# Perceiver, attention and expert layers on 8 cores: order of the work around a top-k search, film gate as a row, FFN bias as a column, weights in two packs

## The chip, the cores and the metric

The kernel runs on the 8 cores of one Trainium2 chip. Each core takes 2 of the 16 samples (`BC = 2`, 32 tokens each, so `TOK = 64` rows) and runs the same program; nothing passes between cores. The metric is device time in microseconds, that of the slowest core.

## The reference, cut to what matters

Three layers, each on a layer norm of `x` and added to `x`. The first is the one that the change touches most:

```python
Q, K = x_text @ Wq, x_vision @ Wk                    # 4 heads of 32; x_vision is 512 x 96
topv, topi = top_k(Q K^T / sqrt(32), 32)             # the 32 largest of 512, per head and token
attn_mean = scatter(softmax(topv)).mean(heads)
c_t = attn_mean @ (x_vision @ Wv) * text_mask
scale_in, shift_in = split(c_t @ W_film_in + b_film_in)
x = layernorm(x_text) * g + b
x = x * (1 + mod_gate * scale_in) + mod_gate * shift_in
y = s4d(x)                                           # causal convolution, 32 taps from a sum over 64 complex states
y = y * (1 + mod_gate * scale_out) + mod_gate * shift_out
xt = x_text + y
h = gelu(layernorm(xt) @ W1 + b1) @ W2 + b2          # 512 hidden
out = layernorm(xt + h)
```

The second layer is one small attention with clamps to half precision. The third is 8 experts of 512 hidden units, gated, with the two best per token chosen.

## The kernel before, in words

Everything is written out by hand for five engines; each has its own program, and semaphores join them. There are no loops over tiles: one core's whole work is one pass. An engine takes its instructions strictly in program order, so a wait of one holds all that stand behind it.

**Loads.** SyncE issues all transfers on one queue in this order: `query`, `first`, mask, `small`, the two halves of `ctxT`, `token`, the film bias row, tmask, `wpack` (all small weights in one), `const`, `row0`, `ctxG`, `rows`, then the expert weights `wg`, `wu`, `wd`. `token` holds `x` and the constant matrices of the Fourier transform.

**Search.** TensorE makes q (L762), the head-split keys' product (L765) and the scores of the two samples (L771), 128 rows (head and token) by 512 each. VectorE finds the 32 largest in four rounds: MAX8 (`largest`, L496) and MATCH_REPLACE8 (`strike`, L500) for each sample, 16 steps counted in the semaphore `search_step`. What was struck is marked, and `prob` (L527) keeps the exponentials of the marked places. Between the first maximum and the second, VectorE also rounds phases (L505) and finishes the layer norm's variance (L509 to L511); ahead of the first maximum it waits for `token` and takes the statistics (L483, L489), a rounding (L485) and a reciprocal (L487).

**Kernel of the convolution.** ScalarE, GpSimd and VectorE make the 32 taps of `K` beside the search: magnitudes by Exp, phases by Sin, powers `Z`, and `Pb` for the first four taps. The rest are products `Z * Pb` summed over the states: 18 taps on VectorE (L540), 10 with products on GpSimd (L1235) and sums on ScalarE (L1088). The four first taps are summed on ScalarE (L1082).

**Film.** `prob` is multiplied by the head mask `headsel` (L814), its result copied (`attnT`), multiplied by `ctxG` (L823), copied (`uT`, with a row of ones for the bias) and multiplied by `wvf` (L827 for the input film, L836 for the output film). `wvf` is Wv times the film weights scaled by `mod_gate` (`wfg`, L1048, L796); its bias row is scaled on ScalarE (L1020). Then `xf` (L552, L553), the forward transform (L838), the taps' transform (L841), their product `spec` (L563) and the inverse (L849).

**FFN.** `b1` and the product of `w1` with `b_ffn` are added by matmuls into the accumulators, long ahead (`bias_hidden`, L777 and L778, in two lots); the hidden units lie in two PSUM banks of two chunks of 64 columns, and GELU (L1110) takes one bank at a time.

**Keep-warm.** `keep_warm(n)` (L732) is n matmuls of constants on TensorE; `pulse(name, value, n)` waits for a semaphore first. They stand in TensorE's program order between the real matmuls.

Of the kernel before, what the change touches and what calls it, by code (L numbers as in the profile page):

```python
# [77 lines left out]
WARM = {"start": 23, "xcT": 8, "q": 12, "qk": 13, "scores": 14}  # L78
# [29 lines left out]
SMALL, NSMALL = pack({"s4": 4 * NS, "log_dt": 1, "powers": NP_, "D_skip": 1, "mod_gate": 1, "g_in": 1, "g_ffn": 1, "b_ffn": 1,  # L108
                      "in_norm": 1, "out_norm": 1})
CONST, NCONST = pack({"ident": P, "sel": T, "stacked": TOK, "inverse": 2 * TOK, "halves": 2})  # L110
TOKEN, NTOKEN = pack({"x": D, "replicate": BC * P, "forward": P, "taps": 2 * P})
WEIGHT, NWEIGHT = pack({"wfilm": 4 * D, "wvT": DV, "w1": HID, "sq": 4 * D, "wout": D, "w2": HC * D, "wrT": E})
ROW0, NROW0 = pack({"b1": HID, "bq": D, "bk": D, "bv": D})
# [3 lines left out]
def shape_constants():  # L117
# [25 lines left out]
        "halves": np.kron(np.eye(2), np.ones((TOK, 1))),  # L143
        "replicate": replicate.reshape(TOK, BC * P),
# [7 lines left out]
def perceiver_layer(nc, ap):  # L152
    with ExitStack() as ctx:
# [17 lines left out]
        ps_hid = [ps_att, ps_set]  # L171
# [3 lines left out]
        ps_tokens = ps_score[0]  # L175
        ps_base = ps_film
# [5 lines left out]
        const = sb("const", [P, NCONST])  # L182
        token = sb("token", [TOK, NTOKEN])
        wpack = sb("wpack", [P, NWEIGHT])
        row0 = sb("row0", [1, NROW0])
# [5 lines left out]
        wvf = sb("wvf", [DV + 1, 4 * D])  # L191
# [11 lines left out]
        x, forward = (token[:, TOKEN[n]] for n in ("x", "forward"))  # L203
        replicate = token[:, TOKEN["replicate"]].rearrange("p (b r) -> p b r", b=BC)
        taps = token[0:T, TOKEN["taps"]].rearrange("p (i f) -> p i f", i=2)
        wfilm, wvT, w1, sq, wout, wrT = (wpack[:, WEIGHT[n]] for n in ("wfilm", "wvT", "w1", "sq", "wout", "wrT"))
        sq = sq.rearrange("p (i d) -> p i d", i=4)
        w2 = wpack[:, WEIGHT["w2"]].rearrange("p (k d) -> p k d", k=HC)
        enorm = rows[:, ROWS["enorm"]].rearrange("p (j d) -> p j d", j=PAIRS)
        ident_tok = const[0:TOK, 0:TOK]  # L210

# [6 lines left out]
        def first_row(name):  # L218
# [5 lines left out]
        wfg = sb("wfg", [D, 4 * D])  # L224
# [4 lines left out]
        diag_in = sb("diag_in", [D, D])  # L229

# [3 lines left out]
        halfneg = sb("halfneg", [P, 2])  # L234

# [16 lines left out]
        uT = sb("uT", [DV + 1, TOK])  # L252
# [98 lines left out]
        half_sin = sb("half_sin", [P, NP_, NS])  # L351
# [18 lines left out]
            "in_query in_first in_small in_ctx0 in_ctx1 in_mask in_tmask in_token in_const in_w in_ctxg in_rows in_row0 in_bfilm "  # L370
            "in_wg in_wu in_wd ones_set mask_ready tmask_ready "
            "xcT_ready xcT_sb q_ready qbd_ready qk_ready qk_sb score_ready "
            "rep_ready scale_ready negmax_ready search_step den_ready exp_ready prob_ready rden_ready selmask_ready headsel_ready attn_ready attnT_sb u_ready uT_sb "
            "var_in_ready rs_in_ready negmean_ready shift0_ready xt0_ready diag_in_ready xg_ready xnb_ready xb_ready film_in_ready film_out_ready film_sb xtF_ready "
# [7 lines left out]
            "s4_dt s4_dta s4_turn s4_kfr s4_kround s4_kang s4_mag s4_half s4_cs s4_squares s4_abs s4_inv s4_G s4_Gb s4_Z s4_P s4_base s4_terms s4_sums s4_first s4_skip s4_K s4_KT s4_KT_sb s4_KF XF_sb "  # L382
            "w2sum_ready w2mean_ready w2c_ready wfg_ready wvf_ready wvf_sb winc_ready winc_sb won_sb "
            "dve_step pool_step"
# [6 lines left out]
        def _(sp):  # L391
# [6 lines left out]
            load(small[:], "small", "in_small")  # L398
# [3 lines left out]
            load(wvf[DV:DV + 1, :], "bfilm", "in_bfilm")  # L402
            load(tmask_u8[:], "tmask", "in_tmask")
            load(wpack[:], "wpack", "in_w")
            load(const[:], "const", "in_const")
            load(row0[:], "row0", "in_row0")
            load(ctxG[:], "ctxG", "in_ctxg")
            load(rows[:], "rows", "in_rows")
# [315 lines left out]
        def _(pe):  # L724
# [56 lines left out]
            for i in range(1, 4):  # L781
                pulse("search_step", i, PULSE)
# [550 lines left out]
```

## Time and profile before

| | us |
|---|---|
| median of 3 runs (lowest, highest) | 66.28 (66.12, 66.38) |
| the profiled execution | 66.27 |
| its span, slowest core (all cores) | 64.2 (63.0 to 64.2) |
| TensorE busy | 57.4 |
| VectorE busy | 42.5 |
| ScalarE busy | 38.2 |
| GpSimd busy | 23.3 |

The span runs from the first to the last instruction of a core; what the time has beyond it lies ahead and behind. TensorE's share is large because the keep-warm matmuls count as busy, so it does not show what sets the end; the chain and the timelines do. The page cuts the span into 40 slices of 1.6 us. In its line of the granted TensorE clock every slice reads 9 (90% of full speed or more) except the last, which reads 5. The DMA engines are busy from the second slice to the twenty-first, that is until about 34 us, with all 9.6 MB that the core loads.

### The profile page before, as it was taken

What the parts mean: (1) busy time and instruction counts of PE and PEld (TensorE: products, weight loads), DVE (VectorE), ACT (ScalarE), POOL (GpSimd) and SP (SyncE); (2) the same over time, 40 slices, a digit from 0 to 9 for tenths busy, and PEclk for the clock granted to TensorE, in tenths of its full rate; (3) what the DMA queues carried; (4) which work ended last, traced back from release to release, by engine and by line L of the source; (5) the groups of instructions that cost most, each with busy time, mean ns of one, the idle gap of its engine ahead of it and who ended that gap; (6) DMA issues with size and microseconds to landing.
All of it is one profiled execution on the core that took longest, in us unless ns stands there. A gap on an engine that the chain in (4) does not pass through costs nothing.

```text
span 64.2 us, 1499 instructions; the slowest of 8 cores (63.0 to 64.2 us)
## 1 busy us (share of the span) xinstructions
PE 57.4 (89%) x525; PEld 41.0 (64%) x525; DVE 42.5 (66%) x177; ACT 38.2 (59%) x129; POOL 23.3 (36%) x36
## 2 busy tenths in 40 slices
PE   5999697599999999999999999999999999987420
PEld 5988426398868899957668867776324553774310
DVE  4209519999999999564467681547399577976330
ACT  5319948899999998665901911036434358946300
POOL 1006717999999996000841037000300003030000
PEclk9999999999999999999999999999999999999995
DMA  0699659999998999999982000000000000000000
GB/s 0 141 119 207 109 191 405 272 327 341 373 390 296 347 316 327 337 327 316 357 347 112 0 10 0 0 0 0 0 0 0 0 0 0 5 0 10 0 0 20
DMA packets 1981, 9.64 MB, mean 150 GB/s; under 512 B 371, under 2 KB 948, under 8 KB 1462
## 3 DMA queue, kind: packets, MB, share of 16 engines
q1 hardware_dynamic: 1974, 9.55, 47.2%
q8 instruction: 4, 0.07, 0.4%
q14 instruction: 3, 0.02, 0.1%
HBM read 9.51 MB, written 0.03 MB: 149 GB/s over the span
## 4 chain that ended last, share of the span: by engine, by line
PE 66%; DVE 11%; DMA 9%; SPq 4%; issue 3%; ACT 2%; DVEq 0%
PE ps_film L732 12%; DMA token<-in_token 9%; PE ps_y L732 7%; PE ps_score L926 6%; PE ps_y L943 3%; PE ps L732 3%; PE ps_score L814 3%; PE ps_film L926 3%; SPq L393 2%; PE ps_q L823 2%; DVE top L496 2%; PE ps_y L873 2%; PE ps L796 1%; PE ps L926 1%; PE ps_q L747 1%
## 5 line engine op out<-in xcount | busy, mean ns | idle before, releaser
L732 PE MATMUL ps_film<-const-bfloat16-1.0 128*128 128x128 bf16 x179 | 16.1, 237 | 1.9 <-DVE top L496 1.0
L732 PEld LDWEIGHTS ps_film<-const-bfloat16-1.0 128*128 128x128 bf16 x179 | 12.2, 108 | 4.9 <-issue 1.8
L991 ACT ACT_TABLE_LOAD x6 | 7.7, 1283 | 0.8 <-PEq L1326 0.7
L732 PE MATMUL ps_y<-const-bfloat16-1.0 128*128 128x128 bf16 x74 | 5.5, 221 | 0.0
L732 PEld LDWEIGHTS ps_y<-const-bfloat16-1.0 128*128 128x128 bf16 x74 | 4.7, 102 | 1.2 <-issue 1.2
L1175 POOL TENSOR_TENSOR rsz<-msz,halfneg 128x1 f32<-128x1 f32 x2 | 1.1, 550 | 10.2 <-ACT junk L1137 10.2
L926 PE MATMUL ps_score<-wg,hT 128*64 128x512 f32 x16 | 4.3, 618 | 0.1
L650 DVE SCALAR_TENSOR_TENSOR sg<-th,ps_score 128x512 f32<-128x512 f32 x4 | 2.8, 688 | 2.4 <-ACT th L1127 2.4
L1127 ACT ACTIVATE th<-ps_score,rhalf 128x512 f32<-128x512 f32 x4 | 2.7, 684 | 2.4 <-PE ps_score L926 1.4
L500 DVE MATCH_REPLACE8 R<-top,R 128x512 f32<-128x512 f32 x6 | 4.0, 670 | 0.0
L540 DVE SCALAR_TENSOR_TENSOR terms<-Z,ps_film 128x128 f32<-128x128 f32 x18 | 3.9, 279 | 0.0
L496 DVE MAX8 top<-R 128x8 f32<-128x512 f32 x6 | 3.8, 672 | 0.0
L1175 POOL TENSOR_TENSOR rs<-vare,halfneg 64x1 f32<-64x1 f32 x3 | 1.6, 547 | 5.0 <-DVE squared L587 4.1
L1235 POOL TENSOR_TENSOR terms<-Z,Pb 128x512 f32<-128x512 f32 (+1 forms) x4 | 3.4, 862 | 0.2
L1203 POOL TENSOR_TENSOR Z<-cs,mag 128x512 f32<-128x512 f32 (+1 forms) x3 | 3.3, 1088 | 0.0
L1088 ACT ACTIVATE terms<-terms 128x128 f32<-128x128 f32 x10 | 2.9, 297 | 0.0
L771 PE MATMUL ps_score<-ctxT,qk 97*128 97x512 f32 x4 | 2.2, 637 | 0.5 <-DMA ctxT<-in_ctxT 0.5
L1175 POOL TENSOR_TENSOR rhalf<-qms,halfneg 128x1 f32<-128x1 f32 x1 | 0.6, 568 | 5.4 <-DVE qms L641 5.4
L943 PEld LDWEIGHTS ps_y<-wd,prT 128*64 128x64 f32 x32 | 1.8, 137 | 1.0 <-issue 1.0
L1241 POOL TENSOR_TENSOR xtF<-xt,film_out 64x128 f32<-64x128 f32 x1 | 0.4, 446 | 5.4 <-ACT xt L1104 5.4
L1180 POOL TENSOR_TENSOR ca<-small 128x256 f32<-128x256 f32 x1 | 0.7, 731 | 4.4 <-DMA small<-in_small 4.4
L943 PE MATMUL ps_y<-wd,prT 128*64 128x128 f32 x32 | 2.1, 275 | 0.2 <-DVE zw L661 0.2
(281 smaller groups left out, 137.0 us busy)
## 6 DMA issues: line engine op xcount, KB each, us to landing
wg<-in_wg SPq DMA_DIRECT2D x1, 2048.0 KB, 16.4
wu<-in_wu SPq DMA_DIRECT2D x1, 2048.0 KB, 22.0
wd<-in_wd SPq DMA_DIRECT2D x1, 2048.0 KB, 26.9
wpack<-in_wpack SPq DMA_DIRECT2D x1, 1140.0 KB, 9.2
rows<-in_rows SPq DMA_DIRECT2D x1, 516.0 KB, 11.2
ctxT<-in_ctxT SPq DMA_DIRECT2D x2, 192.0 KB, 5.3
ctxG<-in_ctxG SPq DMA_DIRECT2D x1, 384.0 KB, 8.9
token<-in_token SPq DMA_DIRECT2D x1, 192.0 KB, 5.9
```

The source lines that it names most:

```text
L496: v.max(top[:, b, r * LANES:(r + 1) * LANES], src).then_inc(s["search_step"], 1)
L500: v.match_replace(R[:, b, :], top[:, b, r * LANES:(r + 1) * LANES], src, TAKEN).then_inc(s["search_step"], 1)
L540: last = v.scalar_tensor_tensor(terms[:, tap, :], Z[:, slot(i)].rearrange("p c n -> p (c n)"), 1.0, ps_base[:, b * 2 * NS:(b + 1) * 2 * NS ...
L650: return mark(v.scalar_tensor_tensor(sg[:, j % 2, :], th[:, j % 2, :], 1.0, ps_gate[j % 2][:, :], ALU.add, ALU.mult))
L732: mm(idle[:, 0:P], unit, unit, start=True, stop=True)
L926: last = mm(ps[j % 2][i * TOK:(i + 1) * TOK, :], hT[:, 0, :], w[:, 2 * j + i, :], start=True, stop=True)
L943: last = mm(ps_z[j % 2][i * TOK:(i + 1) * TOK, 0:D], prT[:, j % 2, c, i * TOK:(i + 1) * TOK], wd[:, 2 * j + i, c, :], start=(c == 0), stop ...
L991: a(nothing[:, n:n + 1], ones[:, 0:1], func)
L1088: a(terms[:, tap, :], terms[:, tap, :], ACT.Copy, accum_out=K[:, tap:tap + 1]).then_inc(s["s4_sums"], 1)
L1175: g.tensor_tensor(dst, src, halfneg[0:dst.shape[0], 0:dst.shape[1]], ALU.pow).then_inc(s[done], 1)
L1203: return g.tensor_tensor(Z[:, part.start + 1:part.stop + 1], cs[:, part], mag[:, part, :].unsqueeze(2).broadcast_to([P, k, 2, NS]), ALU.mult)
L1235: g.tensor_tensor(terms[:, i * BASE + part[0]:i * BASE + part[1], :], z, Pb[:, part[0]:part[1]].rearrange("p b c n -> p b (c n)"), ALU.mul ...
```

## The change: what it does

- `x` is a tensor of its own. It and `small` are issued by ScalarE on its own queue; SyncE's order is `query`, `first`, mask, `ctxT` twice, `token`, film rows, tmask, `const`, `wpack`, `row0`, `ctxG`, `wlater`, `rows`, and the expert weights. `wlater` holds W2, W_out and the router's weights, which `wpack` loses.
- The statistics of the first layer norm stand ahead of the mask on VectorE. The high phases are rounded on ScalarE by adding and subtracting a constant. The low rounding stands ahead of the first score's wait, the reciprocal behind the second maximum. ScalarE gets the cosine as Sin of a quarter turn less the absolute phase in place of a squared half sine, and makes all ten magnitudes at once ahead of the Sin table; the high phases' Sin comes later, behind the head masks' preparation.
- `mod_gate` is no longer multiplied into the weights (`wfg` is gone). It scales `uT` as it is copied, and stands in a row of `uT` beside the bias row; a second row holds the ones for 1 + scale. Both rows come by transfer (`film`).
- `b1` and `w1` times `b_ffn` are summed on TensorE into one column a chunk, copied by ScalarE, and added by GELU as its bias. The hidden chunks lie in four banks, and GELU takes four instructions.
- The first four taps are summed by one reduction on VectorE; the reciprocal of the denominators is split by sample.
- TensorE's order: film_out directly behind film_in, ahead of the transposition of `K`; the product `spec` and the inverse are split in two by bank; keep-warm counts and their places change.

The core of the diff:

```diff
-WARM = {"start": 23, "xcT": 8, "q": 12, "qk": 13, "scores": 14}
+WARM = {"start": 23, "xcT": 10, "q": 12, "qk": 10, "scores": 14}
...
-        ps_hid = [ps_att, ps_set]
+        ps_hid = [ps_att, ps_y, ps_score[1], ps_w]
...
-            load(small[:], "small", "in_small")
             sp.dma_start(ctxT[0:DV, 0], ap["ctxT"][:, 0]).then_inc(s["in_ctx0"], 16)
             sp.dma_start(ctxT[0:DV, 1], ap["ctxT"][:, 1]).then_inc(s["in_ctx1"], 16)
...
+            dve.wait_ge(s["in_x"], 16)
+            step(v.bn_stats(stat[:, 0, :], x[:]))
+            step(v.bn_aggr(mv[:, 0, :], stat[:, 0, :]))
+            v.tensor_scalar(var_in[:, 0:1], mv[:, 0, 1:2], LN_EPS, None, ALU.add)
+            v.tensor_scalar(var_in[:, 1:2], mv[:, 0, 1:2], 1.0 + LN_EPS, LN_EPS ** 2, ALU.mult, ALU.add).then_inc(s["var_in_ready"], 1)
+            v.tensor_scalar(negmean[:], mv[:, 0, 0:1], -1.0, None, ALU.mult).then_inc(s["negmean_ready"], 1)
...
-            dve.wait_ge(s["in_token"], 16)
-            counted = mark(v.bn_stats(stat[:, 0, :], x))
-            need(angles)
-            v.tensor_scalar(kround[:, low, :], kfr[:, low, :], ROUNDER, -ROUNDER, ALU.add, ALU.add).then_inc(s["s4_kround"], 1)
-            dve.wait_ge(s["s4_abs"], 1)
-            v.reciprocal(inv[:, 1, :], inv[:, 0, :]).then_inc(s["s4_inv"], 1)
-            need(counted)
-            known = mark(v.bn_aggr(mv[:, 0, :], stat[:, 0, :]))
...
+            need(angles)
+            v.tensor_scalar(kround[:, low, :], kfr[:, low, :], ROUNDER, -ROUNDER, ALU.add, ALU.add).then_inc(s["s4_kround"], 1)
             dve.wait_ge(s["score_ready"], 1)
             largest(0, 0, ps_score[0][:, :])
-            dve.wait_ge(s["s4_kfr"], 1)
-            v.tensor_scalar(kround[:, high, :], kfr[:, high, :], ROUNDER, -ROUNDER, ALU.add, ALU.add).then_inc(s["s4_kround"], 1)
-
-
-            need(known)
-            v.tensor_scalar(var_in[:, 0:1], mv[:, 0, 1:2], LN_EPS, None, ALU.add)
-            v.tensor_scalar(var_in[:, 1:2], mv[:, 0, 1:2], 1.0 + LN_EPS, LN_EPS ** 2, ALU.mult, ALU.add).then_inc(s["var_in_ready"], 1)
-            v.tensor_scalar(negmean[:], mv[:, 0, 0:1], -1.0, None, ALU.mult).then_inc(s["negmean_ready"], 1)
             dve.wait_ge(s["score_ready"], 2)
             largest(1, 0, ps_score[1][:, :])
+            dve.wait_ge(s["s4_abs"], 1)
+            v.reciprocal(inv[:, 1, :], inv[:, 0, :]).then_inc(s["s4_inv"], 1)
             strike(0, 0, ps_score[0][:, :])
             strike(1, 0, ps_score[1][:, :])
             for r in range(1, ROUNDS):
...
             probabilities(0)
-            dve.wait_ge(s["den_ready"], BC)
-            v.reciprocal(rden[:], den[:]).then_inc(s["rden_ready"], 1)
+            inverted(0)
             strike(1, ROUNDS - 1, R[:, 1, :])
+            inverted(1)
...
+            real = ps_base[:, :].rearrange("p (b c n) -> p b c n", b=BASE, c=2)[:, :, 0, :]
+            v.tensor_reduce(K[:, 0:BASE], real, AX_X, ALU.add).then_inc(s["s4_first"], 1)
...
+            pulse("search_step", found_at(0, 0), PULSE)
+            pe.wait_ge(s["in_token"], 16)
...
-            for i in range(4, 7):
+            for i in range(2, 5):
+                pulse("search_step", i, PULSE + 2)
+            for i in range(5, 9):
                 pulse("search_step", i, PULSE)
             pe.wait_ge(s["in_w"], 16)
-            mm(ps_y[:, 0:D], center, sq[:, 3, :], start=True, stop=True).then_inc(s["winc_ready"], 1)
-            pulse("search_step", 7, PULSE)
-            pe.wait_ge(s["in_row0"], 16)
-            bias_hidden(0)
-            pulse("search_step", 8, PULSE)
-            pe.wait_ge(s["wfg_ready"], 1)
-            mm(ps_set[0:DV, :], wvT, wfg[:], start=True, stop=True).then_inc(s["wvf_ready"], 1)
+            mm(ps_w[:, 2 * D:3 * D], center, sq[:, 3, :], start=True, stop=True).then_inc(s["winc_ready"], 1)
+            mm(ps_set[0:DV, :], wvT, wfilm, start=True, stop=True).then_inc(s["wvf_ready"], 1)
+            column = ps_w[:, 3 * D:3 * D + HC]
+            pe.wait_ge(s["in_const"], 16)
+            mm(column, ident, col("b1"), start=True, stop=False)
+            for k in range(HC):
+                last = mm(column[:, k:k + 1], w1[:, k * P:(k + 1) * P], col("b_ffn"), start=False, stop=(k == HC - 1))
+            last.then_inc(s["bias_ready"], 1)
...
+            spare = ps_q[:, 3 * P:]
+            pe.wait_ge(s["scale_ready"], 2)
+            keep_warm(PULSE, spare)
+            for i in range(11, 15):
...
+            keep_warm(4, spare)
+            pulse("search_step", 15, PULSE + 1, spare)
+            pulse("prob_ready", 1, PULSE, spare)
...
+            keep_warm(8, ps_set)
             pe.wait_ge(s["uT_sb"], 1)
-            mm(ps_fin[0:TOK, 0:2 * D], uT[:], wvf[:, 0:2 * D], start=True, stop=True).then_inc(s["film_in_ready"], 1)
-
-
...
-            mm(ps_fout[0:TOK, 0:2 * D], uT[:], wvf[:, 2 * D:], start=True, stop=True).then_inc(s["film_out_ready"], 1)
             pe.wait_ge(s["xf_ready"], 1)
             mm(ps_w[:, 0:D], forward, xf[:, 1, :], start=True, stop=True).then_inc(s["spec_ready"], 1)
             pe.wait_ge(s["s4_KT_sb"], 1)
             for i in range(2):
-                last = mm(ps_fin[:, (2 + i) * D:(3 + i) * D], taps[:, i, :], KT[:], start=True, stop=True)
-            last.then_inc(s["s4_KF"], 1)
+                mm(ps_freq[i][:, 2 * D:3 * D], taps[:, i, :], KT[:], start=True, stop=True).then_inc(s["s4_KF"], 1)
...
-                last = mm(hidden(k), w1[:, k * P:(k + 1) * P], xhT[:], start=False, stop=(k % (HC // 2) == HC // 2 - 1))
-                if k % (HC // 2) == HC // 2 - 1:
-                    last.then_inc(s["up_ready"], 1)
+                mm(ps_hid[k][:, 0:TOK], w1[:, k * P:(k + 1) * P], xhT[:], start=True, stop=True).then_inc(s["up_ready"], 1)
...
+            act.dma_start(x[:], ap["x"]).then_inc(s["in_x"], 16)
+            act.dma_start(small[:], ap["small"]).then_inc(s["in_small"], 16)
...
+            for k in range(NP_):
+                a(mag[:, k, :], dta[:], ACT.Exp, scale=float(POWERS[k])).then_inc(s["s4_mag"], 1)
...
+                folded = mark(a(fold[:, part, :], kang[:, part, :], ACT.Abs))
...
+                need(folded)
+                a(cs[:, part, 0, :], fold[:, part, :], ACT.Sin, bias=quarter[:], scale=-2 * SIN_MAX).then_inc(s["s4_cs"], 1)
...
+            need(mark(a(kround[:, high, :], kfr[:, high, :], ACT.Copy, bias=ROUNDER)))
+            a(kround[:, high, :], kround[:, high, :], ACT.Copy, bias=-ROUNDER).then_inc(s["s4_kround"], 1)
...
+            turned_angles(1, high)
             load_table(ACT.Exp)
...
+            copy(bias[:], ps_w[:, 3 * D:3 * D + HC], "bias_ready", "bias_sb")
+            copy(winc[:], ps_w[:, 2 * D:3 * D], "winc_ready", "winc_sb")
+            copy(wvf[0:DV, :], ps_set[0:DV, :], "wvf_ready", "wvf_sb")
...
-                a(hg[:, part].rearrange("p k t -> p (k t)"), ps_hid[i][:, 0:HC // 2 * TOK], ACT.Gelu).then_inc(s["gelu_ready"], 1)
+            for k in range(HC):
+                act.wait_ge(s["up_ready"], k + 1)
+                a(hg[:, k, :], ps_hid[k][:, 0:TOK], ACT.Gelu, bias=bias[:, k:k + 1]).then_inc(s["gelu_ready"], 1)
```

## Rows read from the trace of the kernel before

**Rows 1.** spans of two cores, us, and the mean granted TensorE clock
```profile
core 0: 63.1 us, clock 0.991
core 1: 64.2 us, clock 0.989
```

**Rows 2.** the chain that ended last, core 1, start: start us, us, what
```profile
3.41 5.90 DMA token<-in_token
...
9.81 0.46 DVE inv L487
...
11.42 0.60 DVE top L496
12.02 0.68 DVE R L500
```

**Rows 3.** the same chain, from the middle of the search to the inverse
```profile
17.54 0.89 PE ps L796 x2
...
21.24 0.36 PE ps L777 x2
...
21.96 1.16 PE ps_y L732 x18
23.12 0.87 PE ps_score L814 x8
...
27.24 0.61 PE ps_score L827 x2
27.84 0.57 PE ps_y L732 x8
...
28.53 0.57 PE ps_score L836 x2
29.10 0.42 PE ps_w L838 x2
...
30.15 0.69 PE ps_film L732 x10
```

**Rows 4.** timeline of VectorE, core 1: start us, us, engine, line, operation, count
```profile
15.19 0.67 DVE L500 MATCH_REPLACE8 R<-top,R 128x512 f32<-128x512 f32 x1
...
21.84 0.69 DVE L527 SCALAR_TENSOR_TENSOR prob<-R,ps_score 128x512 f32<-128x512 f32 x1
...
26.25 0.28 DVE L540 SCALAR_TENSOR_TENSOR terms<-Z,ps_film 128x128 f32<-128x128 f32 x1
...
28.20 0.28 DVE L553 TENSOR_TENSOR xf<-xf,ps_score 64x128 f32<-64x128 f32 x1
28.40 0.67 DVE L557 TENSOR_REDUCE w2sum<-wpack 128x4 f32<-128x512 f32 x1
```

**Rows 5.** timeline of TensorE, core 1, score matmuls
```profile
7.63 2.16 PE L771 MATMUL ps_score<-ctxT,qk 97*128 97x512 f32 x4 [0.53 <-DMA ctxT<-in_ctxT]
```

**Rows 6.** timeline of VectorE on core 0, second maximum
```profile
10.10 0.68 DVE L496 MAX8 top<-ps_score 128x8 f32<-128x512 f32 x1
```

**Rows 7.** timeline of core 7: q matmul on TensorE, second maximum on VectorE
```profile
5.26 0.66 PE L762 MATMUL ps_q<-xcT,first 128*128 128x64 f32 x2 [0.61 <-DMA first<-in_first]
...
11.17 0.68 DVE L496 MAX8 top<-ps_score 128x8 f32<-128x512 f32 x1
```

**Rows 8.** FFN on core 1: chain of the down matmuls, then ScalarE's timeline
```profile
35.42 1.06 PE ps_y L873 x8
...
35.44 0.28 ACT L1110 ACTIVATE hg<-ps 128x128 f32<-128x128 f32 x1 [0.17 <-PE ps L865]
```

**Rows 9.** timelines of core 1: TensorE's first warm matmuls, two on ScalarE, one on GpSimd
```profile
0.76 2.61 PE L732 MATMUL ps_film<-const-bfloat16-1.0 128*128 128x128 bf16 x23 [0.76 <-PEq L1326]
...
20.27 0.40 ACT L1069 ACTIVATE expT<-top,negmax,scale_x 128x32 f32<-128x32 f32 x1
...
21.63 0.58 ACT L984 ACTIVATE ps_film<-Pb 128x512 f32<-128x512 f32 x1
...
24.93 0.26 POOL L1238 TENSOR_SCALAR K<-small,K 128x1 f32<-128x1 f32 x1
```

More of the change, by code:

```diff
@@ L190, in perceiver_layer @@
         tmask_u8 = sb("tmask_u8", [P, BC], U8)
-        wvf = sb("wvf", [DV + 1, 4 * D])
+        film = sb("film", [DV + 2, 4 * D + TOK])
         wg = sb("wg", [D, E, FF])
@@ L229, in perceiver_layer @@
         diag_in = sb("diag_in", [D, D])
+        bias = sb("bias", [P, HC])
         ones = sb("ones", [1, P])
@@ L471, in _ @@
             step(v.tensor_scalar(turns[:], s4[:, 1, :], dt_[:], 1 / (2 * math.pi), ALU.mult, ALU.mult))
-            done = mark(v.tensor_scalar(whole[:], turns[:], ROUNDER, -ROUNDER, ALU.add, ALU.add))
-            need(done)
+            step(v.tensor_scalar(whole[:], turns[:], ROUNDER, -ROUNDER, ALU.add, ALU.add))
             v.tensor_tensor(frac[:], turns[:], whole[:], ALU.subtract).then_inc(s["s4_turn"], 1)
@@ L476, in _ @@
             v.tensor_copy(qk[0:DV].rearrange("p b r -> p (b r)"), ps_q[0:DV, 256:512]).then_inc(s["qk_sb"], 1)
-            low, high = slice(0, BASE), slice(BASE, NP_)
+            low = slice(0, BASE)
             powers = small[:, SMALL["powers"]][:, low].unsqueeze(2).broadcast_to([P, BASE, NS])
@@ L521, in _, with inverted @@
                         strike(b, r, R[:, b, :])
+            def inverted(b):
+                dve.wait_ge(s["den_ready"], b + 1)
+                v.reciprocal(rden[:, b:b + 1], den[:, b:b + 1]).then_inc(s["rden_ready"], 1)
             def probabilities(b):
@@ L984, in copy, with mark, need @@
                 a(dst, src, ACT.Copy, **kw).then_inc(s[done], 1)
+            steps = [0]
+            def mark(ins):
+                steps[0] += 1
+                ins.then_inc(s["act_step"], 1)
+                return steps[0]
+            def need(value):
+                act.wait_ge(s["act_step"], value)
             loads = list(range(TABLE_LOADS))
@@ L1095, in _ @@
             sum_terms(1, range(UT_AFTER))
-            copy(uT[0:DV, :], ps_q[0:DV, P:P + TOK], "u_ready", "uT_sb")
+            copy(uT[0:DV, :], ps_q[0:DV, P:P + TOK], "u_ready", "uT_sb", scale=small[0:DV, SMALL["mod_gate"]])
             sum_terms(1, range(UT_AFTER, BASE))
@@ L1102, in _ @@
             copy(film_out[:].rearrange("p i d -> p (i d)"), ps_fout[0:TOK, 0:2 * D], "film_out_ready", "film_sb")
-            act.wait_ge(s["shift0_ready"], 1)
-            a(xt0[:], x, ACT.Identity, bias=shift0[:], scale=rs_in[:, 0:1]).then_inc(s["xt0_ready"], 1)
+            need(shifted)
+            a(xt0[:], x[:], ACT.Identity, bias=shift0[:], scale=rs_in[:, 0:1]).then_inc(s["xt0_ready"], 1)
             load_table(ACT.Gelu)
-            for i in range(2):
-                act.wait_ge(s["up_ready"], i + 1)
-                part = slice(i * HC // 2, (i + 1) * HC // 2)
-                a(hg[:, part].rearrange("p k t -> p (k t)"), ps_hid[i][:, 0:HC // 2 * TOK], ACT.Gelu).then_inc(s["gelu_ready"], 1)
+            for k in range(HC):
+                act.wait_ge(s["up_ready"], k + 1)
+                a(hg[:, k, :], ps_hid[k][:, 0:TOK], ACT.Gelu, bias=bias[:, k:k + 1]).then_inc(s["gelu_ready"], 1)
             load_table(ACT.Exp)
@@ L1306, in layouts @@
         own = slice(core * BC, (core + 1) * BC)
-        x = f["x"][own].reshape(TOK, D)
+        x = c(f["x"][own].reshape(TOK, D))
         ctx = f["ctx_768"][own]
@@ L1312, in layouts @@
             "first": first,
-            "token": packed(TOKEN, {"x": x, **k}),
+            "x": x,
+            "token": packed(TOKEN, k),
             "ctxT": c(ctx.transpose(2, 0, 1)),
```

179 lines of the change are left out of this document (75 added, 104 removed).

## Prediction

> **What bounds the kernel now.** I read first the spans of the cores: the time is that of the slowest, core 1, and an ordinary core is about 1.1 us shorter [rows 1]. The reader is to see that the eight cores run one program, so this 1.1 us comes from what differs between them, and it will have to be looked for at the start, where transfers land. The profiled execution took 66.27 us for a span of 64.2, so 2.07 us lie around the span; it stands 0.01 us from the median of the runs, and I sum against 66.27.
>
> Then the chain that ended last, in order of time. It opens with the transfer of `token`, issued at 3.41 and landed at 9.31 [rows 2]. VectorE stands in front of `bn_stats` until then, although the first scores are done earlier: the four score matmuls run from 7.63 to 9.79 [rows 5], about 1.05 us a sample, so the first sample's could be searched from 8.75 and the second's from about 9.7. The first strike of the search comes only at 12.02 [rows 2]. Ahead of it stand the statistics, two roundings, the reciprocal and three small columns.
>
> From the strike on, VectorE runs without a gap to the end of `prob` of the second sample, 21.84 + 0.69 = 22.5 [rows 4]: 10.5 us. The chain view puts this stretch on TensorE, for which the reader should look at what TensorE does there: keep-warm matmuls, the FFN bias pairs (L777, L778) and the 18 keep-warm matmuls at 21.96 [rows 3]. TensorE is a backlog behind the search: it takes the first sample's product of `prob` with the head mask at 23.12, when even the second sample's `prob` is done. The second sample's follows, then the products with `ctxG`, then the film matmul, whose result VectorE is waiting for: the last tap ended at 26.25 + 0.28 = 26.53 and `xf` is written only at 28.20 to 28.48 [rows 4]. And even then TensorE is late: 8 keep-warm matmuls at 27.84 and film_out at 28.53 stand ahead of L838, which starts at 29.10, 0.6 us after its operand [rows 3]. So the distance from first strike to L838 is 29.10 - 12.02 = 17.1 us, of which VectorE's own work is only 10.5 + 4.1 (the taps with `xnb`) + 0.6 (`xf`) = 15.2.
>
> From L838 to the output there is one serial chain through all engines, which the change touches in two places only.
>
> **The change part by part.**
>
> *Start.* The statistics leave the place between the scores and the strike; they run on `x` alone ahead of the mask. The rounding of the high phases goes to ScalarE, the low rounding fills the wait for the scores. What stays between is two maxima of 0.60 and the reciprocal, 0.46 [rows 2]. With the second score ready at 9.7 the strike on core 1 would start at 9.75 + 0.60 + 0.46 = 10.8 instead of 12.0: minus 1.2. On core 0 the second maximum started at 10.10 [rows 6], so its strike was at 10.7; with the same sum its gain can only be a few tenths. On core 7 the second maximum started at 11.17 and its strike at 11.8 [rows 7], and there the wait was another one: TensorE idled 0.61 us for `first` and took the q matmul only at 5.26. Its second score may be ready only shortly before that maximum, and a reciprocal behind it then gives a strike of up to 11.17 + 0.60 + 0.46 = 12.2; I take 12.0, 0.2 later than before. The reciprocal has moved behind the second maximum, out of a place where it was free. The slowest core after the change is then either of core 1's kind (strike 10.8) or of core 7's (12.0). I take the middle, 11.4: minus 0.6, with 0.0 and minus 1.2 as its ends.
>
> *Two transfers on ScalarE's queue.* `x` and `small` are issued there, at the start, so SyncE reaches the two `ctxT` transfers about 0.4 us earlier (one issue). `small` lands earlier, which serves GpSimd and the phases. But `query` and `first` now share the DMA engines with 169 KB that used to be behind them. By core 7's row `first` is what the scores hang on. Ends: 0.4 us earlier scores on a core of core 1's kind, some tenths later `first`; I take zero and keep both for the range. The Trainium skill, "DMA: Bandwidth & Descriptors", section "Issuing engines are not separate DMA queues", says that transfers started on different engines run on the same 16 DMA engines and interleave, so that a second issuer saves only issue time. By that rule `first` lands later and core 7's case is the rule, not the exception; it is a rival below.
>
> *Search to film.* The strikes and maxima are the same 16, 10.5 us. Behind `prob` VectorE gets one new operation, the sum of the four first taps (128x256 into 4 columns out of PSUM). Nearest row: the 128x512 reduction of `w2` in 0.67 [rows 4], so 0.2 to 0.6; I take 0.4. The split of the reciprocal of `den` adds below 0.1. VectorE is then ready with `xf` at strike + 10.5 + 0.1 + 0.4 + 4.1 + 0.6 = strike + 15.7.
>
> TensorE loses the eight bias pairs (in two lots, 0.36 a pair by the L777 row [rows 3]) and gains the bias column: one product with `ident` and four of one column each, bounded by weight loads, at most 4 x 0.36 + 0.36 = 1.8 by the L777 row and at least half of that. It hangs behind the eighth step of the search, which ended at 15.19 + 0.67 = 15.86 [rows 4], strike + 3.8. Behind it come 0.35 of keep-warm, `winc` (about 0.3), `wvf` (0.89, L796 [rows 3]) and the column: bias ready at strike + 7.1. ScalarE copies bias, winc and wvf (0.9 together), makes two `expT` (0.40 and a read of the accumulator each, 0.9 together) and the 0.58 copy of `Pb`, and the first head mask is there at about strike + 9.8 [rows 9]. Before, TensorE started the first sample at strike + 11.1. The rest on TensorE runs as now, 4.1 us from there to the film matmul (23.12 to 27.24), plus 0.25 for four more keep-warm matmuls and 0.1 for two more: film_in starts at strike + 14.3 (0.61), film_out (0.57) follows at + 14.9 and ends at + 15.5. So TensorE, ScalarE and VectorE arrive together, at + 15.5 to + 15.7. The eight keep-warm matmuls (0.57) and film_out (0.57) are no longer between `xf` and L838. L838 starts at about strike + 15.7 against + 17.1: minus 1.4. With three paths within 0.2 us of one another the error is to the late side; ends minus 0.8 and minus 1.7.
>
> GpSimd's share: its last operation on the taps started at 24.93 [rows 9], four microseconds ahead of L838, and it gets earlier phases; the 10 sums on ScalarE follow it by less than that, and lose the four of L1082 ahead of them. That removal is worth nothing by itself, since TensorE's transposition of K waited for other work; its place is paid in the 0.4 on VectorE. The removed `wfg` product and the removed scaling of the one-row bias leave ScalarE ahead of a wait, so nothing as well. Their cover is ScalarE's waits for the search; without it they would cost about 0.6 us each, by the copy of as many columns [rows 9].
>
> *Behind L838.* The split of the frequency product into two banks lets the first half start 0.3 us earlier, but 10 keep-warm matmuls run from 30.15 to 30.84 between the taps' transform and the inverse [rows 3], and the product is ready by then: nothing (without them 0.2). The GELU is now four instructions of 64 columns in place of two of 128 (0.28 each [rows 8]); the down matmuls take 1.06 for four chunks from 35.42 [rows 8], so the last chunk's turn comes 0.8 us after the up matmuls' end: nothing, ends 0 and plus 0.3. The later weight pack is issued behind `ctxG` and is wanted only at 26 us. With all of it minus 0.
>
> Sum: 66.27 - 0.6 (start) - 1.4 (search to L838) = 64.27, forecast 64.3.
>
> **The rivals.**
>
> *Both gains whole (63.0 to 63.7).* The earlier `ctxT` issue and the light front let every core strike at 10.5 to 10.8: 66.27 - 1.2 - 1.4 = 63.7, and 0.4 to 0.7 less if `ctxT` also lands earlier or the middle takes its best end. For it: on core 1 all that stood ahead of the first maximum was the token transfer [rows 2]. Against it: core 7's row on `first` [rows 7]. Chance 0.2.
>
> *`first` sets the start (64.9 to 65.6).* `small` beside `first` on the DMA engines: every core becomes like core 7 or 0.4 later, strike at 12.0 to 12.4: 66.27 - 1.4 + (0.0 to 0.4) = 64.9 to 65.3, and 0.3 more if TensorE falls behind, since the 12 keep-warm matmuls then stand in front of the qk matmul. Chance 0.2, the same numbers when the middle gives only its lower end.
>
> *A new wait in the middle takes it (65.4 to 66.2).* ScalarE's queue holds bias, winc, wvf, `expT`, `Pb` in program order; where the bias column is late everything behind it is late one for one, the first sample's head mask too. It decides when bias is ready beyond strike + 8.5, 1.4 us later than I sum. Chance 0.04 for a result within 0.5% of before (65.94 to 66.60).
>
> *Slower: TensorE's clock.* At the start of the span 23 keep-warm matmuls took 2.61 us, 113 ns each; in the search 18 took 1.16, 64 ns each [rows 3, 9]. The backlog that kept TensorE busy through the search is taken out, and what is left are pulses of 0.35 us per step of 0.6. If the engine falls to its 1.2 GHz level there, the 5.1 us from the first transposition to film_out stretch by up to 113/64, that is by 3.9 us: 64.3 + 3.9 = 68.2. It decides from 2.3 us of stretch, that is when over half of that run is at the lower level. Against it: the granted clock of the kernel before, in which such pulses already stand between the search steps, is full in every slice of the page but the last. The Trainium skill, "TensorE: Matmul & The Clock Gate", section "What's actually happening", says the throttled state is the default and activity releases it, which speaks for this case. Chance 0.06.
>
> **How the numbers follow.** The forecast has 0.5 (its own range 63.8 to 64.8), both gains whole 0.2, `first` 0.2, no change 0.04, slower 0.06. The range takes in the forecast and most of both neighbours: 63.1 to 65.5. About 0.5% is what a measurement can tell from no change here. Faster by more: 0.90; within: 0.04; slower: 0.06.
>
> **What would show it.** VectorE: `bn_stats` before 4 us and no DMA wait between 7.5 and the first maximum; two maxima, a reciprocal and the strike back to back. TensorE idle between pulses in the search, first transposition nearer strike + 9.8 than + 11.1; L838 right behind `xf`, 15.5 to 16 us after the strike. From L838 to the end as before within 0.2. Wrong would be: `first` landed later than before 5.3 on the slowest core, L838 released by film_out or ScalarE, the clock below full between 12 and 30 us, or a DVE wait for `s4_base` or `xg`.

## The result, and the profile after

The kernel after took 64.15 us (median of 4 executions, 63.94 to 65.41); the kernel before, on the same chip, 66.33 (66.12 to 66.69). The ratio is 0.966, 95% interval 0.959 to 0.972: faster by 3.4%, against a forecast of 64.3. The profiled execution of the kernel after is the one of 65.41 us, in which one core started late; the ratios here and below leave such executions out.

The spans of all cores, as in [rows 1]; core 5 stands apart:

```profile
core 1: 60.9 us, clock 0.992
...
core 5: 63.4 us, clock 0.983
```

An ordinary core, the answer to [rows 4, 6]: VectorE on core 1, timeline.

```profile
3.37 0.29 DVE L470 BATCH_NORM_STATS2 stat<-x 64x6 f32<-64x128 f32 x1 [1.34 <-DMA x<-in_x]
...
8.25 0.70 DVE L501 MAX8 top<-ps_score 128x8 f32<-128x512 f32 x1
9.11 0.70 DVE L501 MAX8 top<-ps_score 128x8 f32<-128x512 f32 x1 [0.16 <-PE ps_score L773]
9.73 0.53 DVE L514 RECIPROCAL inv<-inv 128x64 f32<-128x64 f32 x1
...
10.20 0.67 DVE L505 MATCH_REPLACE8 R<-top,ps_score 128x512 f32<-128x512 f32 x1
...
20.02 0.69 DVE L532 SCALAR_TENSOR_TENSOR prob<-R,ps_score 128x512 f32<-128x512 f32 x1
20.63 0.42 DVE L543 TENSOR_REDUCE K<-ps_film 128x4 f32<-128x256 f32 x1
...
25.10 0.28 DVE L559 TENSOR_TENSOR xf<-xnb,ps_score 64x128 f32<-64x128 f32 x1
25.41 0.28 DVE L560 TENSOR_TENSOR xf<-xf,ps_score 64x128 f32<-64x128 f32 x1
```

The statistics are done before 4 us, the second maximum waits for its score alone, and behind it come the reciprocal and the strike. The new reduction holds VectorE for 0.33 (next start minus its own).

TensorE on the same core, the answer to [rows 3]:

```profile
16.63 1.92 PE L739 MATMUL ps_q<-const-bfloat16-1.0 128*128 128x128 bf16 x30
18.48 0.43 PE L803 MATMUL ps_w<-diag_in,xcT 128*64 128x128 f32 x2
18.84 1.17 PE L739 MATMUL ps_q<-const-bfloat16-1.0 128*128 128x128 bf16 x17
19.85 1.03 PE L813 MATMUL ps_score<-headsel,prob 128*128 128x32 f32 x8
...
24.41 0.65 PE L828 MATMUL ps_score<-film 98*64 98x256 f32 x2
24.90 0.59 PE L829 MATMUL ps_score<-film 98*64 98x256 f32 x2
25.42 0.28 PE L836 MATMUL ps_q<-const,K 128*32 128x128 f32 x1
25.75 0.49 PE L838 MATMUL ps_w<-xf,token 64*128 64x128 f32 x2
```

The first transposition (L813) starts 9.7 after the strike (10.18) in place of 11.0, and L838 follows `xf` (25.69) at once. ScalarE's first head mask has moved with it. Core 1 of the kernel before, then of the kernel after:

```profile
22.15 0.52 ACT L1077 ACTIVATE headsel<-selmask,rden 128x32 f32<-128x32 f32 x2
```

```profile
19.39 0.31 ACT L1065 ACTIVATE headsel<-selmask,rden 128x32 f32<-128x32 f32 x1
```

It starts 10.2 behind the strike before and 9.2 after. Now the busy time by stretch, where the kernel was forecast to show gaps:

```profile
core 1: us, PE busy (x) PEld busy (x) DVE busy (x) ACT busy (x) POOL busy (x), PEclk, DMA share, GB/s
10.20:14.20 4.00, 3.66 (x49) 3.05 (x49) 4.00 (x12) 3.94 (x17) 3.86 (x4) 1.00 1.05 314
14.20:19.80 5.60, 5.60 (x69) 4.82 (x68) 5.49 (x14) 5.46 (x14) 5.37 (x6) 1.00 1.02 338
```

From 14.2 on TensorE has no gap, and VectorE, ScalarE and GpSimd hardly any. The granted clock is 1.00 in both stretches.

The core that ended last, its chain in order of time, the answer to [rows 2, 7]:

```profile
1.16 4.33 DMA first<-in_first
5.49 0.14 issue
5.62 0.66 PE ps_q L764 x2
6.28 1.28 PE ps_film L739 x12
7.56 0.91 PE ps_q L767 x2
8.46 1.07 PE ps_film L739 x10
9.53 2.06 PE ps_score L773 x4
...
11.62 0.70 DVE top L501
12.32 0.40 DVE inv L514
12.72 1.33 DVE R L505 x2
```

`first` landed 4.3 us after its issue, and until L773 the keep-warm matmuls took 107 ns each (1.07 for 10). The strike is at 12.7, 2.4 later than on the median core.

To separate start and middle I use four distances on each core, from the timelines. The second and the third hardly depend on the chip or on when transfers land (strike to L838: 17.07 to 17.23 over the cores before, 15.57 to 15.85 after). The first and the fourth do where VectorE waits for `token`: the first goes from 0.84 to 2.17 before and from 1.27 to 2.20 in e1, and is 1.10 to 1.11 on every core after. Medians over the eight cores, us:

| kernel | second score's end to strike | strike to first transposition | strike to L838 | second score's end to L838 |
|---|---|---|---|---|
| before | 1.56 | 11.00 | 17.07 | 18.63 |
| after | 1.11 | 9.68 | 15.58 | 16.68 |
| token wait back (e1) | 1.80 | 9.71 | 15.60 | 17.40 |
| old order, no token wait (e2) | 1.28 | 9.71 | 15.61 | 16.88 |
| film_out late (e3) | 1.11 | 9.69 | 16.08 | 17.18 |
| 20 more keep-warm (e4) | 1.11 | 10.85 | 16.74 | 17.85 |
| first taps on ScalarE (e5) | 1.11 | 9.71 | 15.62 | 16.73 |
| reciprocal early (e6) | 0.66 | 10.13 | 16.04 | 16.72 |
| x and small by SyncE (e7) | 1.11 | 9.68 | 15.57 | 16.68 |
| head mask first (e8) | 1.11 | 9.68 | 15.57 | 16.68 |
| both (e9) | 0.66 | 9.72 | 15.61 | 16.27 |
| bias as pairs (e10) | 1.11 | 11.48 | 17.37 | 18.48 |
| qk copy first (e11) | 1.11 | 10.42 | 16.33 | 17.44 |

From L838 to the last VectorE operation it is 32.9 us in both kernels. The GELU, the answer to [rows 8], is four of these on core 1:

```profile
31.48 0.31 ACT L1096 ACTIVATE hg<-ps_att,bias 128x64 f32<-128x64 f32 x1 [2.78 <-PE ps_att L864]
```

### The profile page after: what moved, and what is told of

It is laid out like the page before. It is cut to its first block, busy times and chain, and to the rows that moved or that the text cites. A ratio compares the mean times of both kernels' runs of the same rounds, so it can differ in the third digit from the quotient of the medians.

```text
span 63.4 us, 1488 instructions; the slowest of 8 cores (60.6 to 63.4 us)
## 1 busy us (share of the span) xinstructions
PE 57.1 (90%) x521; PEld 41.8 (66%) x521; DVE 42.9 (68%) x179; ACT 36.8 (58%) x121; POOL 23.4 (37%) x36
## 4 chain that ended last, share of the span: by engine, by line
PE 69%; DVE 13%; DMA 7%; issue 3%; ACT 2%; SPq 1%; DVEq 0%
PE ps_film L739 12%; DMA first<-in_first 7%; PE ps_score L923 7%; PE ps_q L739 6%; DVE R L505 4%; PE ps L739 4%; PE ps_score L773 3%; PE ps_y L940 3%; DVE top L501 3%; PE ps_score L813 3%; PE ps_film L923 3%; PE ps_q L822 2%; PE ps L869 2%; PE ps_q L767 1%; PE ps_w L793 1%
## 5 line engine op out<-in xcount | busy, mean ns | idle before, releaser
L739 PE MATMUL ps_film<-const-bfloat16-1.0 128*128 128x128 bf16 x184 | 17.2, 250 | 1.1 <-PEq L1316 0.8
L739 PEld LDWEIGHTS ps_film<-const-bfloat16-1.0 128*128 128x128 bf16 x184 | 13.8, 115 | 4.2 <-issue 2.1
L1161 POOL TENSOR_TENSOR rsz<-msz,halfneg 128x1 f32<-128x1 f32 x2 | 1.1, 550 | 10.2 <-ACT junk L1123 10.2
L739 PE MATMUL ps_q<-const-bfloat16-1.0 128*128 128x128 bf16 x63 | 4.4, 221 | 0.0
L739 PEld LDWEIGHTS ps_q<-const-bfloat16-1.0 128*128 128x128 bf16 x63 | 4.0, 103 | 0.2 <-issue 0.2
L739 PE MATMUL ps<-const-bfloat16-1.0 128*128 128x128 bf16 x31 | 2.5, 222 | 0.0
L501 DVE MAX8 top<-ps_score 128x8 f32<-128x512 f32 x2 | 1.4, 699 | 1.3 <-PE ps_score L773 1.3
```

Of the source, the lines that this page charges most:

```text
L501: v.max(top[:, b, r * LANES:(r + 1) * LANES], src).then_inc(s["search_step"], 1)
L739: mm(idle[:, 0:P], unit, unit, start=True, stop=True)
L1161: g.tensor_tensor(dst, src, halfneg[0:dst.shape[0], 0:dst.shape[1]], ALU.pow).then_inc(s[done], 1)
```

## The experiments

Lines are those of the kernel after. Times are medians of the executions compared; ratios are to the kernel before on the same chip.

**e0, the kernel after again, five rounds.**

> The changed kernel again, as the base for the others of this series. If the profile after the change is typical of its slow-start case (core 5: strike at 12.7), the median stays near 64.1 and the slowest core differs from run to run. From first strike to the forward transform 15.6 to 15.8 us on every core.

63.9 us, ratio 0.960 (0.956 to 0.965); the profiled execution, 63.92, strikes between 10.42 and 11.05. This is the reference for what follows.

**e1 and e2, the old front.** Statistics, reciprocal and both roundings go back to their old places on VectorE, the high rounding from ScalarE; GpSimd takes the power of the variance later to match:

```
+ dve.wait_ge(in_x); dve.wait_ge(in_token)      # e1; in e2 in_x alone
+ bn_stats; kround low; reciprocal inv; bn_aggr
  largest(0, 0)
+ kround high; var_in; var_in; negmean
  largest(1, 0)
```

> VectorE's front as in the kernel before (statistics behind a wait for the token transfer, reciprocal, high rounding and three columns between the maxima), everything else as changed. If the front's order is worth what was predicted (0.6 on the slowest core), the time is 0.4 to 1.0 above the changed kernel. If the start is set by the transfer of first alone, it is within 0.3. From strike to the forward transform 15.6 to 16.0 in both cases.

> The same old order, but the statistics wait for x alone and not for token. Tells the wait from the work: if the late token was the larger part, this is 0.2 to 0.3 above the changed kernel (0.35 of rounding and 0.18 of columns between the maxima less the 0.40 of the reciprocal) and the run with the token wait is clearly above it; if the work between the maxima was, both are equal.

e1: 64.2 us, 0.968 (0.963 to 0.974), 0.3 to 0.5 more than e0, the lower end of what I expected. e2: 63.9 us, 0.960 (0.954 to 0.967), the same as e0. VectorE on core 5 of e1:

```profile
9.30 0.29 DVE L504 BATCH_NORM_STATS2 stat<-x 64x6 f32<-64x128 f32 x1 [1.06 <-DMA token<-in_token]
...
11.31 0.68 DVE L496 MAX8 top<-ps_score 128x8 f32<-128x512 f32 x1
```

So the gain of the front is the wait for `token`: 0.5 between the second score's end and the strike. The order of the work is worth 0.2 there and nothing that the time shows.

**e3, film_out late**, with 8 keep-warm matmuls in its place as before.

```
-  mm(ps_fout, uT, wvf[:, 2 * D:])
+  keep_warm(8, ps_set)
   tr(ps_q, K, ident)
+  mm(ps_fout, uT, wvf[:, 2 * D:])
```

> film_out back behind the transposition of K and eight keep-warm matmuls in its place, as in the kernel before. If these two stood between xf and the forward transform, that transform starts 0.6 to 1.1 later than xf's end and the time is 0.6 to 1.0 above the changed kernel. If VectorE's taps alone set the stretch, the time is the same within 0.3.

64.4 us, 0.968 (0.963 to 0.973), 0.5 more than e0 and a little less than expected. From the end of `xf` to L838 it is 0.56 on every core, against 0.05. This term of the sum is 0.5.

**e4, 20 keep-warm matmuls ahead of the first transposition.**

```
-  pulse("prob_ready", 1, PULSE, spare)
+  pulse("prob_ready", 1, PULSE + 20, spare)
```

> The kernel after, with 20 more keep-warm matmuls on TensorE between the second sample's finished probabilities and the first transposition (about 20 x 0.06 = 1.2 us of TensorE work). My prediction took 1.4 us out of the stretch from strike to the forward transform because TensorE arrived at its first transposition with queued work. If TensorE's arrival at that transposition sets the stretch, the transposition starts 1.0 to 1.2 us later than strike+9.8, strike to forward transform goes from 15.6 to 16.6-16.8, and the time is 64.8 to 65.1 us. Rival, that VectorE's tap sums (which need no transposition) end last there: both figures stay within 0.3 of the kernel after (15.6 to 15.9; 63.9 to 64.2 us).

65.0 us, 0.986 (0.980 to 0.992), which is 0.9 and 1.2 more than e5 and e6 on the same chip. 1.2 us of TensorE became 1.17 at the transposition and 1.16 at L838: there is no slack.

**e10, the FFN bias in the old form on TensorE.** Both lots of bias matmuls stand at their old places, and there is no column; GELU gets no bias, so the output lacks it:

```
-  mm(column, ident, b1); 4 x mm(column[:, k], w1_k, b_ffn)
+  pairs(0)                       # behind winc
   ...
+  pairs(1)                       # between steps 13 and 14 of the search
```

> The kernel after, with TensorE's work for the FFN bias in the form of the kernel before: no bias column (1.1 us of TensorE, and its copy on ScalarE), and the two lots of bias matmuls (1.4 us each) at their old places, written to a spare region; the bias itself is left out of the GELU, so this part of the output is missing. If the bias matmuls were the backlog, first transposition at strike + 11.2 to 11.5 (kernel before: 11.0 to 11.2, after: 9.8), forward transform at strike + 17.0 to 17.3, time 65.3 to 65.6. Rival, that ScalarE's head mask, which the change also made earlier, was what counted: the transposition stays below strike + 10.3 and the time below 64.5.

Timeline of TensorE, core 1 of e10:

```profile
19.12 0.39 PE L793 MATMUL ps_q<-small,wpack 128*128 128x64 f32 x2
19.43 0.43 PE L794 MATMUL ps_q<-ones,row 1*128 1x64 f32 x2
19.79 0.43 PE L793 MATMUL ps_q<-small,wpack 128*128 128x64 f32 x2
20.16 0.43 PE L794 MATMUL ps_q<-ones,row 1*128 1x64 f32 x2
20.52 0.52 PE L740 MATMUL ps_q<-const-bfloat16-1.0 128*128 128x128 bf16 x6
20.97 0.43 PE L810 MATMUL ps_w<-diag_in,xcT 128*64 128x128 f32 x2
21.34 1.17 PE L740 MATMUL ps_q<-const-bfloat16-1.0 128*128 128x128 bf16 x17
22.35 0.69 PE L820 MATMUL ps_score<-headsel,prob 128*128 128x32 f32 x5
```

65.9 us, from one execution, so without an interval. The transposition is back at 11.5 and L838 at 17.4, a little beyond the kernel before. So without the new form of the bias nothing of the gain at the first transposition is left, and the earlier head mask alone is worth nothing: on these cores the mask was ready at strike + 9.5 to 9.7. It does not follow that the mask did not have to move. In the kernel before it was ready at strike + 10.5, and e11 below shows what a later mask does. The gain needed both.

**e5, the first taps summed on ScalarE.**

```
-  v.tensor_reduce(K[:, 0:BASE], real, AX_X, ALU.add)
+  for tap in range(BASE): a(terms[:, tap, 0:NS], Pb[:, tap, 0, :], ACT.Copy, accum_out=K[:, tap])
```

> The kernel after, with the sums of the first taps back on ScalarE (as many accumulating copies as the kernel before had) and without the one reduction on VectorE (0.42 us). If VectorE's chain of taps is what ends last ahead of the gated rows xf, the last tap ends 0.3 to 0.4 sooner after the strike and the time is 63.5 to 63.7 us. If film_out from TensorE and ScalarE arrives with it, ScalarE's four copies (0.26 each) or the transpositions end last: same within 0.2 us, 63.8 to 64.1.

64.1 us, 0.970 (0.962 to 0.977): no gain, all distances those of the kernel after within 0.05. VectorE on core 1 now stands:

```profile
25.69 0.27 DVE L545 SCALAR_TENSOR_TENSOR terms<-Z,ps_film 128x128 f32<-128x128 f32 x1
...
26.36 0.28 DVE L557 TENSOR_TENSOR xf<-xnb,ps_score 64x128 f32<-64x128 f32 x1 [0.39 <-PE ps_score L826]
```

What VectorE is spared it waits for film_in. The reduction on VectorE costs nothing.

**e6, the reciprocal ahead of the first maximum.**

```
+  dve.wait_ge(s4_abs, 1); v.reciprocal(inv)
   largest(0, 0); largest(1, 0)
-  dve.wait_ge(s4_abs, 1); v.reciprocal(inv)
   strike(0, 0)
```

> The kernel after, with the reciprocal of the sums (0.40 us) moved ahead of the first maximum on VectorE, so that it waits for the bias sums, and not between the second maximum and the strike. If the second score is what ends last and the two maxima run as the scores come, strike comes 0.3 to 0.4 sooner and the time is 63.5 to 63.6 us. Rival, that the sums it needs are later than the first score: the maxima are held behind it, and the strike comes at the same time or up to 0.5 later, 63.9 to 64.4 us.

63.8 us, 0.967 (0.959 to 0.974). The strike came 0.45 sooner behind the second score, and L838 on the median core not at all: the 0.45 went into a wait. TensorE on core 0 of e6:

```profile
18.61 1.17 PE L739 MATMUL ps_q<-const-bfloat16-1.0 128*128 128x128 bf16 x17
20.29 1.05 PE L813 MATMUL ps_score<-headsel,prob 128*128 128x32 f32 x8 [0.51 <-ACT headsel L1065]
```

TensorE and VectorE had moved with the search; ScalarE, which works from 5.9 to 20.4 on that core without a wait of over 0.15, had not. It is not so on every core: on core 2 and on core 7, the slowest of this execution, the mask was ready at strike + 9.6, and L838 came 16.3 behind the second score's end, 0.4 sooner. On core 7 the search had started late, and ScalarE had time to spare.

**e8, the first head mask ahead of the copy of Pb, and e9, both edits.**

```
   act: expT
+  headsel[0]
   copy(ps_base, Pb)
-  headsel[0]
   headsel[1]
```

> The kernel after, with ScalarE's first head mask ahead of its 0.58 copy of Pb (the second mask stays behind it). In the kernel after ScalarE works without a gap from 5.9 to 20.2 and hands over the first head mask at 20.2; TensorE's keep-warm matmuls ahead of the first transposition end at 20.4. If TensorE and ScalarE are tied there, the mask 0.3 to 0.5 sooner alone moves nothing: first transposition at strike + 9.7 to 9.8, forward transform at strike + 15.6 to 15.7, 63.9 us. Rival, that ScalarE alone sets it: both 0.3 to 0.5 sooner, 63.5 us.

> The kernel after, with both: the reciprocal ahead of the first maximum (which alone brought the strike from 1.1 to 0.65 behind the second score and yet left the forward transform where it was, with TensorE idle 0.5 for ScalarE's head mask) and the head mask ahead of the copy of Pb. If VectorE, TensorE and ScalarE bind together, the two edits that each gave nothing give 0.4 to 0.5 together: second score's end to forward transform 16.2 to 16.3 in place of 16.7 to 16.8, time 63.4 to 63.5 us. Rival, that a fourth path (GpSimd's products and their sums on ScalarE, the second sample's transposition behind 10 keep-warm matmuls) holds the film: within 0.2 of the kernel after, 63.7 to 63.9.

e8: 64.5 us, 0.966 (0.958 to 0.973), all distances those of the kernel after. On its core 1 ScalarE, then TensorE:

```profile
19.99 0.32 ACT L1064 ACTIVATE headsel<-selmask,rden 128x32 f32<-128x32 f32 x1 [0.32 <-DVE rden L527]
```

```profile
19.47 1.17 PE L739 MATMUL ps_q<-const-bfloat16-1.0 128*128 128x128 bf16 x17
20.48 0.69 PE L813 MATMUL ps_score<-headsel,prob 128*128 128x32 f32 x5
```

The mask is ready at 20.3 and the transposition still starts at 20.48, behind 17 keep-warm matmuls: here TensorE's own queue sets it, on all eight cores at strike + 9.7. In the kernel after it is a tie. On cores 0 and 6 the mask is ready only at + 9.8 and the transposition starts at + 9.9; on seven cores of e0 it starts 0.14 behind the end of the mask, the distance that it also has in e11, where TensorE stands idle for the mask.

e9: 64.0 us, 0.957 (0.951 to 0.964), and the distance from the second score's end to L838 falls by 0.41 on the median core, where each edit alone gave nothing. The distance, 16.27, is the 16.2 to 16.3 that I expected; the time is not the 63.4 to 63.5. The ratio is the lowest of all runs, by 0.6 us beside e8 on the same chip, but the intervals of e8 and e0 overlap with it: that the time fell is not shown.

**e7, x and small issued by SyncE again.**

```
-  act.dma_start(x); act.dma_start(small)
+  sp: query, first, x, mask, small, ctxT, ...
```

> The kernel after, with the two transfers that it moved to ScalarE's queue (the rows x and the block of small constants) issued by SyncE as in the kernel before, x ahead of the mask and the small block behind it. If two issuing engines make the transfer of the first block late on some cores (my rival that the first block sets the start), the q matmul comes at 4.3 us on every core and fewer executions reach 65 us: 63.5 to 63.9 us. If the moved transfers were worth something, each later transfer of SyncE comes about 0.6 later: the scores wait for the last of them, strike +0.3 to +0.6, 64.2 to 64.5 us. If neither is on the path: 63.8 to 64.0.

64.4 us, 0.975 (0.970 to 0.980), beside e5's 64.1, 0.970 (0.962 to 0.977), on the same chip: the intervals overlap. The median strike is at 10.89, and at 10.87 in e5 and 10.78 in e4, whose edits leave the start alone; so a gain of the second issuer in the strike is not shown. The q matmul is at 4.57 to 4.86, closer together than with two issuers (e0: 4.18 to 5.07), but in the kernel before, with one, it was at 4.45 to 5.26. For `small` it bought little: issued 0.7 sooner than in the kernel before, it took a median of 3.8 us to land in the kernel after and 4.2 in e0, in place of 3.35. That agrees with the Trainium skill, "DMA: Bandwidth & Descriptors", section "Issuing engines are not separate DMA queues": a second issuer saves the issue time and shares the same engines. `x`, of 32 KB, lands 2.2 to 3.0 us after its issue at 0.7, in time for statistics before 4 us.

**e11, the copy of qk ahead of the phase operations, the low rounding behind the first maximum.**

```
+  copy qk
   wait s4_dt; turns; whole; frac
-  copy qk
   kfr
-  kround low
   largest(0, 0)
+  kround low
```

> The kernel after, with VectorE's copy of the head-split keys' product (qk) ahead of its three phase operations, which wait for the transfer of the small constants, and with the low rounding between the two maxima. In nearly all cores of the runs so far the copy comes 1.53 us behind ScalarE's first operation on the small constants (5.46 and 7.04, 6.50 and 7.82, 6.90 and 8.43) and not behind the product it copies (6.6 to 6.7). If that wait sets the scores, the copy comes at 6.5 to 6.7 on every core whose `first` is in time, strike on the median core 0.2 to 0.4 sooner and on a core with late small constants 0.8 to 1.0 sooner; strike to forward transform stays 15.6 to 15.9; time 63.3 to 63.7 us, and fewer executions above 65. Rival, that the scores then wait for ctxT, or that the phases come late for GpSimd and ScalarE: scores sooner, but no gain in the time, 63.8 to 64.2.

65.5 us, 0.981 (0.972 to 0.991), the opposite of what I expected. The strike came no sooner, and TensorE then waited for ScalarE. What ScalarE waited for on core 7 (the waits: us in total, times, longest):

```profile
ACT fold L1023 <- POOL kang L1179: 1.2, 1, 1.2
```

And TensorE on the same core:

```profile
21.07 1.05 PE L813 MATMUL ps_score<-headsel,prob 128*128 128x32 f32 x8 [0.55 <-ACT headsel L1065]
```

The phases reach GpSimd later, so ScalarE's gapless run starts later: the head mask is ready only at strike + 10.2 to 10.5, the transposition stands 0.14 behind it on every core, strike to L838 grew by 0.75, and ordinary cores end that much later than in e0. The copy of qk now stands 0.04 behind the product that it copies, and that product ended at 6.3 to 7.3, when the copy had also come before (6.6 to 7.5 in e0); so in this execution the small constants were not the bound. Another part of this time lies behind L838, where the kernel is as after: cores 6 and 7 had a granted clock of 0.94 over the span and took 34.4 us there, 1.5 more than the rest. What stays open is how the 65.5 divides between the two.

## Why the prediction was right, point by point

- **Middle, minus 1.4:** minus 1.5 measured (17.07 to 15.58). The first transposition gave 1.3, film_out and its keep-warm matmuls no longer between `xf` and L838 gave 0.5 (e3), and 0.3 went back, since from the transposition to the end of `xf` it is 5.8 in place of 5.5. The prediction had that term too, 0.25 and 0.1 for six more keep-warm matmuls.
- **Who sets the transposition:** the step "head mask at strike + 9.8" had the right number and half of the mechanism. The mask was ready at + 9.5 to 9.8 and does set the transposition on some cores. The prediction did not sum when TensorE's own queue would be through, and that ended at the same moment (e8); with the old bias work it ends at + 11.5 (e10), with the mask late the transposition is late too (e11). That the two met was luck. The sign "TensorE idle between pulses" holds in the first 4 us of the search only.
- **Three paths together at + 15.5 to + 15.7:** right, and e5, e6 and e9 show it: on the median core VectorE relieved by 0.33 or ahead by 0.45 gains nothing, ScalarE and VectorE relieved together gain 0.4. There is a fourth in it, GpSimd's phases that ScalarE needs (e11).
- **Start, minus 0.6:** taken as the middle of two cases, and both were seen. In the ordinary case the slowest core struck at 11.05 (e0) against 11.96, minus 0.9, inside the stated ends of 0.0 and minus 1.2; 66.27 - 0.9 - 1.5 = 63.9 is e0's time. The scores ended no sooner there (9.95 against 9.79): the gain lies between the second score's end and the strike, 2.17 before and 1.10 after. In the late case the strike at 12.7 gives 66.27 + 0.7 - 1.5 = 65.5 against 65.41 measured; that is outside them, as the prediction had 12.0 and its rival at most 12.4. No execution has to land on the middle: the four were 63.94, 63.96, 64.34 and 65.41, and that their median comes within 0.15 of the forecast is in part luck.
- **The rival "`first` sets the start":** it came about in some executions, not in all, and with the wrong cause. A late `first` alone does not give the late strike; the matmuls at the start must be slow as well, as the last section shows. It was so on core 7 of the kernel before, where the prediction put all on `first` [rows 7].
- **The reciprocal out of a place where it was free:** right in the strike (0.45, e6), but on the median core worth nothing at L838, since ScalarE would not have followed.
- **Costs:** the new reduction 0.33 (0.4 said); the transfers on ScalarE's queue nothing that e7 shows (zero said); GELU and the split of the frequency product together nothing, as said (32.9 behind L838 in both kernels); the granted clock stayed 1.00 on every core up to 45 us.

## What to carry to other kernels

When four engines fill a stretch without gaps, a test that relieves one and shows nothing does not show that its work was free: relieve two at once before giving up (e6 and e8 against e9), and look at the slowest core by itself, where one may be enough (core 7 of e6). A test that puts the old load back on one engine shows that its removal was needed, not that it was all that was needed (e10 and e11). Measure by distances between events on the same core where the time itself hangs on which core starts late. And filler work that keeps an engine busy is work: each keep-warm matmul ahead of the transposition was paid in full (e4).

## What the runs showed of the hardware that was not expected

On core 5 the keep-warm matmuls took 107 ns each from 8.46 on, and on core 1 some 62 ns each from 6.41 on, while the granted clock of both stretches is given as 1.00. Two cores of one execution of e8 show what that does. TensorE on core 2, then on core 3:

```profile
5.63 0.41 PE L764 MATMUL ps_q<-xcT,first 128*128 128x64 f32 x2 [1.13 <-DMA first<-in_first]
...
7.06 0.75 PE L739 MATMUL ps_film<-const-bfloat16-1.0 128*128 128x128 bf16 x10
```

```profile
5.55 0.66 PE L764 MATMUL ps_q<-xcT,first 128*128 128x64 f32 x2 [0.68 <-DMA first<-in_first]
...
8.19 1.27 PE L739 MATMUL ps_film<-const-bfloat16-1.0 128*128 128x128 bf16 x10
```

`first` was equally late on both, yet core 2 struck at 11.56 and core 3 at 12.33. In the profiles of the changed kernel and its variants five cores still took 107 ns a keep-warm matmul just ahead of the scores. Their q matmul came at 5.1 to 5.6 and their scores ended at 11.2 to 11.6. Thirteen other cores had the q matmul as late, were at 59 ns by then, and ended their scores at 9.3 to 10.5. So the late strike goes with the slow matmuls and not with a late `first` alone. Nor does it take an idle TensorE: on core 7 of e10 it had stood for nothing since its first matmul, and the strike came at 12.37. In the kernel before, the 12 keep-warm matmuls behind the q matmul took 1.49 on core 7 and 0.86 on core 0. Why they are slower where the clock reads full stays open.

VectorE's low rounding took 0.81 with GpSimd's product of the high phases beside it (core 1), and 0.29 on core 5, where GpSimd worked on 64x2 elements.
